# The context's exponentials turned by transposing DMAs instead of by TensorE

**Profiler page.** How to read it: one execution, slowest core, us unless ns; L and a number is a source line. 1 busy time by engine, 2 the same in 40 slices (tenths; PEclk the granted TensorE clock), 3 DMA queues, 4 the chain that set the end, 5 groups by cost and what they waited for, 6 DMA issues and landing times. The chain is left out here.

```text
span 3064.8 us, 45759 instructions
## 1 busy us (share of the span) xinstructions
PE 2877.8 (94%) x17600; PEld 1676.2 (55%) x17600; DVE 1586.2 (52%) x3444; ACT 972.4 (32%) x1541; POOL 159.2 (5%) x619
## 2 busy tenths in 40 slices
PE   3889899998989999899869999999999999999999
PEld 2666566566666566566434544545445445445444
DVE  5787878788787878878563222222222222222221
ACT  4554536365464545534351001011011010110110
POOL 0000000000000000000000000000000000000000
PEclk7999999999999999999979999999999999999999
DMA  7224234152422425124161111011011011011010
GB/s 277 75 97 173 83 112 171 70 206 76 164 112 87 170 96 206 49 97 165 55 213 56 42 42 55 28 56 56 28 56 56 28 56 56 28 56 49 35 42 28
DMA packets 58782, 276.35 MB, mean 90 GB/s; under 512 B 4611, under 2 KB 4611, under 8 KB 33539
## 3 DMA queue, kind: packets, MB, share of 16 engines
q1 hardware_dynamic: 58566, 273.33, 24.0%
HBM read 206.20 MB, written 67.11 MB: 89 GB/s over the span
## 5 line engine op out<-in xcount | busy, mean ns | idle before, releaser
L185 PE MATMUL bw_bank<-wt,lnT 128*128 128x512 f16 x4608 | 1013.1, 380 | 1.7 <-DVE wt L172 1.6
L185 PEld LDWEIGHTS bw_bank<-wt,lnT 128*128 128x128 f16 x4608 | 451.2, 98 | 536.7 <-DVE wt L172 3.7
L1246 DVE SCALAR_TENSOR_TENSOR xt<-bw_bank,unscale,xt 128x512 f32<-128x512 f32 x128 | 93.2, 749 | 895.1 <-PE bw_bank L1359 895.1
L185 PE MATMUL w_bank<-ctxN,probT 128*128 128x512 f16 x1536 | 339.0, 381 | 3.3 <-DVE xt L652 1.9
L185 PE MATMUL bw_bank<-w,lnT 128*128 128x512 f16 x1536 | 337.3, 379 | 0.0
L1229 ACT ACTIVATE lnT<-bt_bank 128x512 f16<-128x512 f32 x128 | 66.5, 603 | 662.5 <-PE bt_bank L1388 662.5
L185 PEld LDWEIGHTS w_bank<-ctxN,probT 128*128 128x128 f16 x1536 | 149.5, 98 | 200.0 <-DVE xt L652 15.6
L185 PEld LDWEIGHTS bw_bank<-w,lnT 128*128 128x128 f16 x1536 | 148.3, 98 | 174.1 <-issue 0.8
L185 PE MATMUL t_bank<-ctxT,ln3T 128*128 128x512 f16 x768 | 170.7, 379 | 4.7 <-DVE expT L642 2.8
L185 PE MATMUL t_bank<-w,ln3T 128*128 128x512 f16 x768 | 171.0, 379 | 4.0 <-DVE expT L642 4.0
L652 DVE TENSOR_TENSOR xt<-w_bank,xt 128x512 f32<-128x512 f32 x256 | 158.9, 682 | 2.7 <-PE w_bank L912 2.4
(11 more groups left out here) (160 smaller groups left out, 3373.4 us busy)
## 6 DMA issues: line engine op xcount, KB each, us to landing
xt<-x SPq DMA_DIRECT2D x64, 1024.0 KB, 7.0
crow<-c_rows SPq DMA_DIRECT2D x32, 1024.0 KB, 5.0
ctxN<-c_rows SPq DMA_DIRECT2D x32, 1024.0 KB, 5.3
x<-xt SPq DMA_DIRECT2D x32, 1024.0 KB, 4.6
out<-xt SPq DMA_DIRECT2D x32, 1024.0 KB, 5.5
w<-c_cols SPq DMA_DIRECT2D x16, 1024.0 KB, 9.0
ctxT<-c_cols SPq DMA_DIRECT2D x16, 1024.0 KB, 8.7
ln2T<-w SPq DMA_DIRECT2D x32, 512.0 KB, 6.0
```

The costliest lines, as they stand in the source:

```text
L185: last = nc.tensor.matmul(dst, left(hl, c), right(hr, c), start=(c == 0 and n == 0), stop=(stop and c == blocks - 1 and n == 2))
L1246: nc.vector.scalar_tensor_tensor(part, wbank.bank("main", slot, k)[:], unscale[:, 0:1], part, ALU.mult, ALU.add).then_inc(wbank.sem("main" ...
```

**Old kernel.**

| what | value |
|---|---|
| time, median of 3 | 3067.45 us (3064.14 to 3069.42) |
| span of the profiled execution | 3064.8 us |
| TensorE busy | 2877.8 us (94%) |
| VectorE busy | 1586.2 us (52%) |
| ScalarE busy | 972.4 us (32%) |
| TensorE busy from 600 to 800 us | 190.05 us of 200 |
| VectorE busy from 600 to 800 us | 165.77 us of 200 |
| ScalarE busy from 600 to 800 us | 105.09 us of 200 |
| DMA share from 600 to 800 us | 0.31 |

**Task.**

```python
x = x + linear_attention(layernorm(x), ctx, ctx)   # 8 heads of 64 rows a sequence:
                                                   # q softmaxed over a head's 64 rows, k over the 2048 columns,
                                                   # kv = k v^T over the columns (64 x 64 a head), out = kv^T q
x = x + routed_lora(layernorm(x))                  # 8 experts of rank 16, top 1
x = x + softmax_attention(layernorm(x), ctx)       # scores and values from the same context
x = x + ffn_lora(layernorm(x), W, b)               # 2048 x 2048 plus a gated low rank
```

**Change tried.** The exponentials are scaled and split into f16 halves in rows: ScalarE writes exp_half[0], VectorE exp_half[1]. SyncE then issues one transposing DMA for each half, which writes expT. TensorE's transposes and their four PSUM fills a slot are gone. All loops of both stages are written out, and the scratch space for dynamic DMAs is set to 1024.

```diff
+    exp_half = sb("exp_half", [P, 2, D], F16)
...
-    T_STAGES = [("expT", 4, 1), ("scores", 1, -2), ("whT", 1, -1), ("probT", 1, -2), ("ln2T", 4, 0), ("ln3T", 4, -1)]
+    T_STAGES = [("scores", 1, -2), ("whT", 1, -1), ("probT", 1, -2), ("ln2T", 4, 0), ("ln3T", 4, -1)]
...
+    def exp_turned(eng, slot, offset, half):
+        eng.wait_ge(expT_loaded[half], 16 * (slot.n + offset) + 16)
...
# SyncE
+                if here(slot, 1):
+                    if here(slot, 0):
+                        wbank.wait_filled(sp, "kvs", slot.back(1))
+                    for half, ready in enumerate((exp_high, exp_low)):
+                        sp.wait_ge(ready.sem, ready.after("exp", slot))
+                        sp.dma_start_transpose(expT[:, half], exp_half[:, half, :]).then_inc(expT_loaded[half], 16)
...
-                        tbank.wait_read(sp, "expT", slot, 3)
+                        sp.wait_ge(exp_low.sem, exp_low.after("exp", slot))
                     sp.dma_start(crow[:], c_rows[bass.ds(b * ROWS + j * P, P), :]).then_inc(c_loaded.sem, 16)
...
# ScalarE
-                    high("expT", slot, expT, 4, scale=PS)
+                    act.wait_ge(cexp_ready.sem, cexp_ready.after("cexp", slot.back(1)))
+                    if here(slot, 0):
+                        act.wait_ge(exp_low.sem, exp_low.after("exp", slot.back(1)))
+                        exp_turned(act, slot, 0, 0)
+                    nc.scalar.activation(exp_half[:, 0, :], crow[:], ACT.Copy, scale=PS).then_inc(exp_high.sem, 1)
...
# VectorE
-                    low("expT", slot, expT, 4, scale=PS)
+                    dve.wait_ge(exp_high.sem, exp_high.after("exp", slot))
+                    if here(slot, 0):
+                        exp_turned(dve, slot, 0, 1)
+                    nc.vector.scalar_tensor_tensor(exp_half[:, 1, :], crow[:], PS, exp_half[:, 0, :], ALU.mult,
+                                                   ALU.subtract).then_inc(exp_low.sem, 1)
...
# TensorE
-                if here(slot, 1):
-                    pe.wait_ge(cexp_ready.sem, cexp_ready.after("cexp", slot.back(1)))
-                    transposed(tbank, "expT", slot, lambda c: crow[:, c * P:(c + 1) * P])
...
-                    tbank.wait_read(pe, "expT", slot, 3)
+                    for half in range(2):
+                        exp_turned(pe, slot, 1, half)
...
# all engines, both stages
-            for s in range(first, TPB):
-                stages(Slot(s))
-            with pe.Fori(0, (batches - 2) // 2) as r:
-                for s in range(TPB, 3 * TPB):
-                    stages(Slot(s, r))
-            for s in range(tiles - TPB, tiles + 2):
+            for s in range(first, tiles + 2):
                 stages(Slot(s))
...
-    nc = bacc.Bacc("TRN2", target_bir_lowering=False, num_devices=1)
+    nc = bacc.Bacc("TRN2", target_bir_lowering=False, num_devices=1, dynamic_dma_scratch_size=1024)
```

More of the change, by code:

```diff
@@ L304, in pass_a @@
     pool_steps = counted("pool_steps", [("attn1", 2, 0), ("up", 3, -1), ("ln1", 2, 1)])
-    high_ready = counted("t_high", [("expT", 4, 1), ("probT", 1, -2), ("ln3T", 4, -1)])
+    exp_high = counted("exp_high", [("exp", 1, 1)])
+    exp_low = counted("exp_low", [("exp", 1, 1)])
+    expT_loaded = [sem(f"expT_loaded{h}") for h in range(2)]
+    high_ready = counted("t_high", [("probT", 1, -2), ("ln3T", 4, -1)])
     scan_loaded = counted("scan_loaded", [("scan", 16, 0)])
@@ L442, in stages @@
                     sp.dma_start(xt[:, j, 0:DC * AG], ag.rearrange("p c a -> p (c a)")).then_inc(shared.ag_loaded, 16)
-            for s in range(first, TPB):
-                stages(Slot(s))
-            with sp.Fori(0, (batches - 2) // 2) as r:
-                for s in range(TPB, 3 * TPB):
-                    stages(Slot(s, r))
-            for s in range(tiles - TPB, tiles + 2):
+            for s in range(first, tiles + 2):
                 stages(Slot(s))
@@ L1107, in schedule @@
     def schedule(eng, stages):
[L1109 to L1114, removed]
+        for s in range(first, tiles):
             stages(Slot(s))
```

**Outcome.** New time over old: 0.9941, so faster.

The changed kernel takes 3048.74 us (median; 3047.09 to 3049.76) against 3066.59 us: a ratio of 0.9941, 95% interval 0.9928 to 0.9955. It is 17.9 us faster, where 42 us were forecast (3067 to 3025); the time lies inside the range.

A forecast was written before the change was run, and what follows sets the result against it. TensorE was taken to set the first stage's pace, except once in four slots, where it waits for ScalarE. 3067 - 46 (transposes removed) + 4 (first tile), nothing for the loops, = 3025 us; range 2995 to 3085.

The forecast's parts named there:

- about 43: First stage: length in us of a slot, in which TensorE sets the pace and stands idle for little more than waits.
- Nothing for the loops written out.: All loops written out instead of looped: claimed to change the time by nothing.
- 24 of 32 slots gain 1.91 us, 46 us.: First stage: 16 transposes leave each slot, saving 1.91 us of TensorE time except once in four slots; 46 us in all.
- the 7 us wait: Once in four slots TensorE waits about 7 us for ScalarE's context-row splits; shorter TensorE work only lengthens this wait.
- Some 4 us back for the first tile.: Start of first stage: the first tile's transposes queue behind the first loads, giving back some 4 us.
- The rival: transposing DMAs too slow for the product.: Key-value product: transposing DMAs of 9 us each land at 823, 4 us late; kernel takes 3134 us; slower 0.30.

**Why the prediction was wrong in size.**

It had the direction, and about two fifths of the size. The sum was 46 us saved by the turning, 4 us lost at the first tile, and nothing for the loops. Three quarters of the measured gain come from that last part: with the loops written out alone (and the scratch size set), and TensorE still turning the exponentials, the kernel took 3053.08 us, 13.4 of the 17.9 us. Turning by DMA is worth only 4.3 us on top: it saved about 24.5 us in the slots that TensorE bounds and nothing in the others, where longer waits for VectorE took it up; and it lost 17.4 us at the two ends of the first stage, which came back (17.2 us) when nothing but the order of SyncE's transfers was changed. The intervals of the two ratios overlap (0.9947 to 0.9975 and 0.9928 to 0.9955), so the 4.3 us rest on the traces, in which the last slot of the first stage begins 6.2 us earlier than with the loops alone. Turning by DMA with the loops kept was not run.

Slots are timed here by the transposition of wh that TensorE does once in each; an interval is the time from one to the next. They averaged 44.6 us before, not "about 43"; nothing in the sum hangs on that.

**"Nothing for the loops written out."** Wrong. In the kernel before, TensorE paused about 3 us at the head of each of two new rounds (3.15 us with nothing in the profile that it waited for, 2.76 us put down to a copy of VectorE), and ran the next product 1.5 to 1.8 us longer. The two rounds made 9.5 us; an earlier start of 2.6 and a second stage shorter by 1.4 us make up the rest. The two slots of 46.5 us stood in the timeline of before, among slots of 41.7 us.

**"24 of 32 slots gain 1.91 us, 46 us."** This is the step that failed. The price was nearly right, the count was not: of 29 intervals away from the ends 14 gained, by 1.75 us each, 24.5 us. One slot in four was taken as bound by another engine, the one with the 7 us wait for ScalarE. There are two such slots, and in both it is VectorE that took the gain. In the slot before the long one VectorE splits twelve pieces of context rows between two groups of divisions, and TensorE's wait for the divided numerators grew from 0.6 to 2.2 us as TensorE came earlier. In the long slot the 7 us wait did not lengthen, as the prediction had it (six of them, 41.5 us before and 40.6 after); there the wait for the numerators grew from 0.80 to 1.85 us, and the wait for VectorE's copy of the routing logits, behind six column splits of 4.50 us together, from 0.54 to 1.95 us (one such slot read with the loops alone and with the change). The two intervals went from 42.61 to 42.91 and from 53.74 to 53.41 us.

That it is VectorE, and not the new DMAs beside that slot's 4 MB loads, is shown for the numerators by taking about 4 us of work a slot from VectorE and leaving every DMA: with the change the two intervals fell to 40.36 and 51.33 us, the 26.2 us for which TensorE's matmuls waited for the numerators went, and over 29 intervals the turning was worth 45.9 us instead of 23.6. The wait for the routing copy stayed with that cut (11.3 us in six waits), so for it the cause is read from the profile alone. Which of the two cuts on VectorE counts for which slot was not tried apart.

**"Some 4 us back for the first tile."** Right in size for that tile, by luck, and too little for the start. VectorE reads the first tile's product at 50.95 us, 46.94 with the loops alone: 4.0 us. But the reason given, transposes that queue behind the first loads, did not hold: SyncE issued the first at 38.36 us, as the high half became ready, and each landed 4.5 to 4.6 us after its issue. What the step left out is what stands behind the transposing DMAs: SyncE waits for the second tile's halves and issues both before it comes to the loads behind them, so that the load for VectorE's scan of W goes out 6.5 us later and the scan that waits for it begins 8 us later; the first slot's transposition of wh comes 9.7 us later than with the loops alone. At the other end the last transposing DMAs stand behind four 1 MB loads of the next stage's weights, and that slot took 47.57 instead of 39.91 us. This was not foreseen. Both losses went with another order in SyncE's queue: with the scan's load ahead of the transposing DMAs and the weight loads behind them the kernel took 3031.55 us, 17.2 us less. The scan's load then also stands ahead of the 4 MB of context columns, which it does not with the loops alone, so some of this gain is more than what was lost.

**The rival: transposing DMAs too slow for the product.** It had them take 9 us each, from 805 us on (in the row it reads the high half is complete only at 806.06). In the middle of the stage they were not too slow: the median is 4.5 us and the longest 9.0, and nothing waited for one. The fear came true at the two ends, for the first tile and behind the weight loads.

So the sum by the traces, 3064.8 to 3044.9 us: loops -13.5; slots bound by TensorE -24.5; start +9.7; end +7.7. That makes -20.6 for -19.9 measured. Two of the misses cancel by luck: the 13.5 us of the loops make up for the 13.4 us that the ends cost beyond the 4 us foreseen. What is left of the error, 21.5 us, is the 46 us that were 24.5.

**What to carry to other kernels.**

Before counting "saving per slot times slots", look at every slot of the repeating pattern for what its engine would wait for next if it came that much earlier: here a slot with only a 0.6 us wait for another engine had no more room than one with 7 us. When work moves to a DMA that one engine issues in order with others, its place among the other transfers at the first and the last slot, where large loads cluster, must be read as well as its place in the middle. And a change that rewrites loops on the way is two changes: price each alone.

**What the hardware showed that was not expected.**

A transposing DMA held SyncE much longer than a plain one: 2.1 us (median of 64) for 512 KB, against 0.33 us for a 1 MB load of x in a plain slot. It also takes more of the DMA engines. The queue's share rose from 24.0% of 3064.8 us to 30.9% of 3044.9, by 205 us, or 3.2 us of all 16 engines for each of 64 transfers; at the rate of the kernel before (273.33 MB in 736 us) 512 KB would take 1.4 us.

A new round of a loop cost TensorE more than the pause. From 574 to 584 us, which holds the round's first product, the granted clock averaged 0.83 with the loop: 0.54 from 576.7 to 580.0, right after the pause, so nearly all of that at the lower of the two levels, 1.2 GHz, and 1.00 from 580 to 584. With the loops written out it was 1.00 from 568 to 578, which holds the same product. The row of the kernel before:

```profile
574.00:584.00 10.00, 7.23 (x51) 7.23 (x52) 3.29 (x10) 3.94 (x6) 0.00 (x0) 0.83 0.55 205
```

(From the table of stretches of the kernel before: length, busy us of TensorE, its weight loads, VectorE, ScalarE and GpSimd, then granted clock, DMA share and GB/s.)
